# A graph attention kernel: GpSimd's row gathers held to a short queue

**Profiler page.** How to read it: one execution, slowest core, us unless ns; L and a number is a source line. 1 busy time by engine, 2 the same in 40 slices (tenths; PEclk the granted TensorE clock), 3 DMA queues, 4 the chain that set the end, 5 groups by cost and what they waited for, 6 DMA issues and landing times.

```text
span 3980.3 us, 34697 instructions
## 1 busy us (share of the span) xinstructions
PE 2725.5 (68%) x8758; PEld 1941.0 (49%) x8758; DVE 2172.6 (55%) x5289; ACT 1590.8 (40%) x3374; POOL 2471.6 (62%) x2616
## 2 busy tenths in 40 slices
PE   0377777777788237777777777833777777777783
PEld 0255555555555225555555555622555555555553
DVE  5255656555566326565656565631565565655563
ACT  0144444444445114444444444521344444444442
POOL 4666666666664466666666666546666666666652
PEclk9755555555555555555555555555555555555555
DMA  7123232323232212323232222221232222222211
GB/s 280 44 86 99 92 104 81 115 81 97 88 97 73 77 44 81 104 81 116 80 104 92 87 97 78 81 83 48 61 100 73 89 84 88 73 94 78 70 66 63
DMA packets 132187, 350.72 MB, mean 88 GB/s; under 512 B 48602, under 2 KB 88927, under 8 KB 112792
## 3 DMA queue, kind: packets, MB, share of 16 engines
q1 hardware_dynamic: 44856, 278.14, 18.5%
q0 software_dynamic: 84688, 57.11, 8.1%
q10 hardware_dynamic: 2448, 13.24, 0.8%
HBM read 136.37 MB, written 211.97 MB: 88 GB/s over the span
## 4 chain that ended last, share of the span: by engine, by line
PE 28%; another core or an unknown queue 24%; issue 17%; ACT 14%; DVE 11%; POOL 3%; DMA 2%; DVEq 0%; ACTq 0%; POOLq 0%
PE o_ps L540 11%; PE f_ps L529 11%; PE xT_ps L520 5%; DVE U L980 5%; ACT f_low L636 4%; ACT wide_ps L670 3%; ACT xT L628 3%; ACT up L681 3%; DVE U L965 1%; DVE rows L904 1%; POOL edge_first L444 1%; ACT ef_new L654 1%; DVE lr L914 1%; DMA f_low<-dst_tab,last_idx 1%
## 5 line engine op out<-in xcount | busy, mean ns | idle before, releaser
L433 POOL DMA_INDIRECT rows<-nf_tab,src_sb x2424 | 2287.2, 944 | 1195.9 <-issue 669.7
L540 PEld LDWEIGHTS o_ps<-w_out,lr 128*128 128x128 f32 x4848 | 1138.4, 329 | 1504.2 <-issue 1420.5
L540 PE MATMUL o_ps<-w_out,lr 128*128 128x36 f32 (+1 forms) x4848 | 1079.0, 377 | 775.2 <-ACT ef_new L654 412.9
L529 PE MATMUL f_ps<-xT,w_edge 97*128 97x512 f32 x1212 | 1177.8, 1074 | 100.6 <-ACT xT L628 53.5
L914 DVE TENSOR_TENSOR lr<-f_ps,f_low 128x512 f32<-128x512 f32 x606 | 415.4, 685 | 1479.1 <-ACT f_low L636 900.6
L520 PE MATMUL xT_ps<-ident,rows 128*97 128x128 f32 x2424 | 693.4, 439 | 191.7 <-DVE rows L904 185.8
L980 DVE TENSOR_TENSOR_SCAN U<-wide_ps,U 128x272 f32<-128x272 f32 (+1 forms) x1224 | 796.9, 714 | 7.3 <-ACT wide_ps L670 7.0
L520 PEld LDWEIGHTS xT_ps<-ident,rows 128*97 128x97 f32 x2424 | 526.3, 283 | 196.3 <-issue 187.3
L648 ACT ACTIVATE sc<-o_ps 128x16 f32<-128x16 f32 x606 | 112.7, 186 | 1254.4 <-remote 1049.1
L628 ACT ACTIVATE xT<-xT_ps 97x512 f32<-97x512 f32 x606 | 360.4, 595 | 308.5 <-PE xT_ps L520 159.9
L670 ACT ACTIVATE wide_ps<-e_dec 128x289 f32<-128x289 f32 (+1 forms) x612 | 400.6, 677 | 193.9 <-DVE U L980 139.5
(11 more groups left out here) (132 smaller groups left out, 594.7 us busy)
## 6 DMA issues: line engine op xcount, KB each, us to landing
u_tab<-up SPq DMA_DIRECT2D x150, 1088.0 KB
rows<-nf_tab,src_sb POOLq DMA_INDIRECT x2424
first_st<-edge_first SPq DMA_DIRECT2D x48, 768.0 KB
ef_tab<-ef_new SPq DMA_DIRECT2D x32, 768.0 KB
ef_st<-ef_tab SPq DMA_DIRECT2D x32, 768.0 KB
edge_first<-first_st ACTq DMA_DIRECT2D x16, 768.0 KB
ef_st<-in_edge_attr_dram SPq DMA_DIRECT2D x16, 672.0 KB
first_st<-edge_first SPq DMA_DIRECT2D x3, 640.0 KB
```

The costliest lines, as they stand in the source:

```text
L433: eng.indirect_dma_start(rows[q % RING][:, c * K:c * K + D], None, nf_tab[:, :], bass.IndirectOffsetOnAxis(ap=src_sb[:, t:t + 1], axis=0)) ...
L529: eng.matmul(f_ps[y][:, :], w_edge[l][:, :], xT[y][0:K, :], start=True, stop=True).then_inc(f_ready, 1)
L540: mm = eng.matmul(o_ps[:, u * m:(u + 1) * m], lr[y][:, u * P:(u + 1) * P], w_out[l][:, 0:m], start=True, stop=True)
```

**Timings so far.**

- median of three runs: 3981.19 us (3980.95 to 3982.8)
- the profiled execution's own time: 3982.23 us
- its span in the profile: 3980.3 us
- mean granted TensorE clock: 0.52
- busy: PE / DVE / ACT / POOL: 2725.5 / 2172.6 / 1590.8 / 2471.6 us
- column gathers on GpSimd (L433): 2424, 2287.2 us
- chain that ended last: PE / unknown queue / issue / ACT / DVE / POOL: 28 / 24 / 17 / 14 / 11 / 3%

**Reference program.**

```python
f_ni, f_nj, f_fij = nf @ W_ni, nf @ W_nj, ef @ W_fij
f_out = leaky_relu(f_ni[src] + f_nj[dst] + f_fij + bias, 0.2).reshape(-1, H, D)
e = einsum('ehd,hd->eh', f_out, attn)
a = exp(e - segment_max(e, dst)[dst]); a = a / segment_sum(a, dst)[dst]
h_out = segment_sum(((nf @ W_node).reshape(-1, H, D))[src] * a[:, :, None], dst)
nf, ef = h_out.mean(axis=1), f_out.mean(axis=1)      # next layer
...
out = x + nf                                         # first nf: relu(layernorm(x))
```

**Modification.**

`indirect_dma_start` is given a second semaphore, `written`, which GpSimd itself increments when it has written the DMA's descriptors; the semaphore given by `then_inc` still counts the data's arrival. Before each indirect DMA of the kernel, `pace` makes GpSimd wait on `written`, so that DMA number n is issued only when DMAs 0 to n-4 have been written. The wait on `turned` stays.

```diff
+QUEUED = 4
...
+        written = sem("written")
...
+                begun = [0]
+
+                def pace():
+                    if begun[0] >= QUEUED:
+                        eng.wait_ge(written, begun[0] - QUEUED + 1)
+                    begun[0] += 1
...
                         if c % GT == 0 and n >= LEAD:
                             eng.wait_ge(turned, n - LEAD + 1)
                         if t == SUP and l == 0:
                             eng.wait_ge(counted, NCOL)
+                        pace()
                         eng.indirect_dma_start(rows[q % RING][:, c * K:c * K + D], None,
                                                nf_tab[:, :],
                                                bass.IndirectOffsetOnAxis(
-                                                   ap=src_sb[:, t:t + 1], axis=0)
+                                                   ap=src_sb[:, t:t + 1], axis=0), engine_sem=written
                                                ).then_inc(src_rows[q % RING][c // GT], 16)
```

More of the change, by code:

```diff
@@ L416, in _ @@
                 for b in range(NCOL):
+                    pace()
                     eng.indirect_dma_start(slots[b], None, dst_tab[:, :],
                                            bass.IndirectOffsetOnAxis(
-                                               ap=last_idx[:, b:b + 1], axis=0)
+                                               ap=last_idx[:, b:b + 1], axis=0), engine_sem=written
                                            ).then_inc(chunk_in[b // WCOLS], 16)
@@ L447, in scatter_first @@
                                                nf[:, b * D:(b + 1) * D], None,
-                                               bounds_check=P * T - 1, oob_is_err=False
+                                               bounds_check=P * T - 1, oob_is_err=False, engine_sem=written
                                                ).then_inc(first_out, 16)
@@ L453, in gather_d1 @@
                     eng.wait_ge(tab_out, l * 16 + 16)
+                    pace()
                     eng.indirect_dma_start(nf_d1[:, :], None, nf_tab[:, :],
-                                           bass.IndirectOffsetOnAxis(ap=d1_idx[:, 0:1], axis=0)
+                                           bass.IndirectOffsetOnAxis(ap=d1_idx[:, 0:1], axis=0), engine_sem=written
                                            ).then_inc(d1_in, 16)
@@ L481, in _ @@
                     eng.wait_ge(u_out[1], 16 * (kk // 2))
+                    pace()
                     eng.indirect_dma_start(u_end[:, :], None, u_tab[:, :],
-                                           bass.IndirectOffsetOnAxis(ap=end_get[:, 0:1], axis=0)
+                                           bass.IndirectOffsetOnAxis(ap=end_get[:, 0:1], axis=0), engine_sem=written
                                            ).then_inc(end_in, 16)
                     eng.wait_ge(j, l * JS + JS)
+                    pace()
                     eng.indirect_dma_start(u_tab[:, :],
```

**After the run.** Run time stayed within half a per cent, up by 0.19%.

| | before | after |
|---|---|---|
| median | 3981.79 us (3979.39 to 3988.07, 33 runs) | 3989.53 us (3984.73 to 3998.17, 33 runs) |
| ratio | | 1.0019, 95% interval 1.0014 to 1.0025 |
| the profiled execution's own time, its span | 3982.23, 3980.3 us | 3982.93, 3980.8 us |
| POOL busy | 2471.6 us | 2472.1 us |

What follows compares the result with a forecast made beforehand. The prediction took a standstill shared by all engines, with TensorE's signals held up by GpSimd's queue, as the bound. From 3,981 us, two thirds to three quarters of a 526 us gain gave about 3,600 us, between 3,450 and 3,990.

Steps and rivals of the forecast that it cites:

- case for the other side: Queue depth isn't the cause, standstills stay, added wait costs 48 us: 4,029 us; slower by over 0.2% had chance 0.20.
- the standstill: In a layer's middle, ScalarE idles before reading formed scores: 190 reads, 1049 us; GpSimd idles at 204 gathers, 487 us.
- if a full queue is what holds the signals, the standstills go: At GpSimd's gathers, a queue of at most four ends the standstills, leaving GpSimd's rate as limit, 3,018 us for 606 groups.
- the warning: Only about four gathers were left in GpSimd's queue when TensorE's signals stopped, so its depth might not be the cause.
- two thirds to three quarters: Share of GpSimd's possible 526 us gain expected, after a longer gap (73 us estimated) and some remaining standstill: about 3,600 us.
- 526 us of idle time beyond its gaps: GpSimd's idle time that isn't issue, 487 + 40 us, all taken as possible gain: 3,981 to 3,455 us.
- 5.0 us a group: GpSimd's rate as the limit: 0.94 us and a 0.30 us gap, 1.25 us a gather; 3,018 us for 606 groups.
- The added wait: GpSimd's wait before each gather, looking three DMAs back, 3.7 us; in the opposing case 0.02 us at each of 2,424 gathers.

**Why the prediction was wrong.**

The prediction was 3,600 us, between 3,450 and 3,990, and faster with a chance of 0.62. Measured were 3,989.5 us, 0.19% more than before (3,981.8 us). That this lies inside the range, by half a microsecond, is luck: the outcome within 0.2% had a chance of 0.18, and the range's upper end follows from no step of the prediction. Its own case for the other side gave 4,029 us, which the range leaves out.

- **Main cause.** The change caps how many DMAs stand in GpSimd's queue, and what costs the time is how long GpSimd works on gathers without a rest: TensorE's signals of finished work come late when it has done so for some 8 to 10 us. The cap leaves that as it was. The gathers still come in bursts of 12 with no gap above 0.45 us (152 such bursts before, 160 after), and 295 and 275 of the 606 score reads by ScalarE come more than 1.2 us after the scores were formed, by 1,433 and 1,406 us in all. Ahead of 191 and 187 of these ScalarE stood idle for more than 1 us, and they make 1,242 and 1,245 us of it. Nor did the cap lengthen GpSimd's gaps between gathers: 2,200 were 0.2 to 0.45 us before and 2,205 after.
- **What bounds the kernel: half right.** The prediction read the standstill from two rows, scores formed by 497.93 us and read at 503.63, and took it that TensorE's signals are held up by GpSimd. That much stands, whatever it is in GpSimd's work that holds them. With every fourth gather left out the kernel took 3,233.8 us, 0.804 of its kernel before, and at the end of a layer, where no gather runs, a group takes 4.42 us and no signal is late, against 5.75 us in the stretch with gathers.
- **The step that failed: "if a full queue is what holds the signals, the standstills go".** With the cap at one DMA, so that nothing stood in the queue behind the gather at work, 391 reads were late, by 1,639 us, and the kernel took 1.0067 of the time before. Without GpSimd's wait on the transposes' count the kernel took 5,535 us, and with the cap in addition 5,541 us: the cap can't stand in for that wait. The prediction itself had the warning, that only about four gathers were left when the signals stopped, and gave it to the weaker side.
- **What stands in its place.** All reads of scores formed 10 to 12.5 us into a burst are late (113 of 113 before, 115 of 115 after), each with ScalarE idle ahead of it, while of those formed in a burst's first 7.5 us only 12 of 349 before are late with ScalarE idle ahead of them (over 1 us); with every fourth gather left out, bursts of six gathers had 5 late reads in 121 bursts, those of nine 104 in 95. With GpSimd's wait on the transposes' count left out, most bursts were 48 gathers long and signals came up to 37 us late. A forced rest after eight gathers left 5 late reads of 606. Whether the writing of the descriptors or the gathers' data under way is what holds the signals stays open: before, at reads more than 4 us late, the last packet of the gathers' queue had ended 1.15 us earlier (median).
- **The sum: wrong in kind.** It gave back two thirds to three quarters of GpSimd's 526 us of idle time beyond its gaps, as if GpSimd could run at 5.0 us a group with no rest. That idle time is the rest after which the signals come through; the same 1.25 us rate kept up for 48 gathers is what made the kernel 1.376 times as long. A rest by waiting for the last gather's landing cost more than the late signals did: 805 us of idle instead of 524, and a ratio of 1.0441 with the lateness gone.
- **The other side.** The case that the prediction put against itself, that the queue's depth isn't the cause and the standstills stay, is what came about; only its price was too high. The added wait was to cost 0.02 us at each gather, 48 us. The measured 7.7 us are less than a sixth of that. Where they lie stays open: the two profiled executions differ by only 0.5 us of span, so their traces can't show it.

The Trainium skill gives GpSimd a queue depth of 8 ("Advanced Engine Details and Errata", Engine Queue Depths). If an indirect DMA takes one place of it, a cap of four should hold something back. No run here reads the queue's depth; the runs with caps of four and one show that it doesn't decide.

**What to carry to other kernels.**

Before limiting a queue, find whether the limit would ever be reached: a gap that is 0.30 us before and after says that it isn't. When an engine's idle time looks like free capacity, ask what happens at the moment it rests; here the others' signals come through, and taking the rest away made the kernel 38% longer. Where GpSimd issues indirect DMAs back to back, look for a way to make fewer gathers before you change when they run: a quarter fewer took 20% off here (a kernel that leaves work out), and every change of their timing that was run gained nothing or lost.

**What the runs showed of the hardware.**

- While GpSimd works through indirect DMAs without a rest (0.94 us of writing descriptors each, 1.25 us apart), TensorE's signals of finished work stop coming through after about 8 to 10 us. Ahead of the 158 reads for which ScalarE idled more than 4 us in the kernel before, GpSimd's last gather had ended 2.2 to 2.3 us earlier in the middle half. Within bursts of 40 to 144 gathers late signals came 7 to 37 us late: 36.4 us at most in bursts of 48, 37.1 us at most in the longest.
- ScalarE's and VectorE's signals weren't held: 1,042 recorded updates of theirs came within 0.02 us of their instruction's end in the kernel before, against 204 of 484 recorded score updates of TensorE over 1 us late.
- GpSimd's own increment for an indirect DMA (`written`) is recorded 0.01 us after the end of its 0.94 us in the kernel after.
- Gaps of 0.55 and 0.75 us in every group didn't prevent it; with rests after six gathers (1.5 us or more in 105 of 120) or after eight (at least 1.99 us) few or none were late. What length of rest is enough wasn't tried, nor is it shown by what path GpSimd's work, or that of its DMAs, reaches TensorE's signals.
- A wait for the descriptors of the DMA just in front costs nothing in the middle of a group (0.30 us gaps as before) and 0.25 to 0.45 us at each of a group's first two gathers.
